# Transposes of the probabilities one unit later, a fifth probability buffer, and the first queries of a batch moved ahead of the last output product

## The diff under test

`LAG` goes from 3 to 4 and the probability buffers from 4 to 5; the value products follow one slot later. The first queries of a batch are split in two: the rope products (`first_ropes`) stand ahead of the last output product, in banks 6, 7, 0 and 1, the latent products and the transposes (`first_latents`) behind it. The wait for the last residual addition (which frees bank 5) is gone there, since the transposes use banks 4 and 3. In the first batch the products for `wvo` and ScalarE's copies of them come between the two halves, in banks 4, 5, 2 and 3. On VectorE the first rotations come ahead of the last residual addition and the normalization of the batch's output; on ScalarE the root of that normalization comes behind the copies of the latent queries.

```diff
-        prob, e = carve(r2, e, (4, SEQ))
+        prob, e = carve(r2, e, (5, SEQ))
...
-        VO_BANKS = (0, 1, 2, 3)
+        VO_BANKS = (4, 5, 2, 3)
...
-        LAG = 3
+        LAG = 4
...
-        VALUES_AT = {12: 0, 16: 1, 20: 2}
+        VALUES_AT = {13: 0, 17: 1, 21: 2}
...
+        def prob_slot(g, u):
+            return (NU * g + u) % 5
...
-            def first_queries(b):
+            def first_ropes(b):
                 g = GROUPS * b
                 pe.wait_ge(A["cq"], 3 * b + 3)
                 rope_product(g, 0, (6, 7))
-                rope_product(g, 1, (4, 5))
-                if b == 0:
-                    prep_values(pe)
+                rope_product(g, 1, (0, 1))
+
+            def first_latents(b):
+                g = GROUPS * b
                 pe.wait_ge(A["qs"], QSTEPS * g + 2)
                 latent_product(g, (6, 7))
                 pe.wait_ge(A["qs"], QSTEPS * g + TB)
+                if b == 0:
+                    pe.wait_ge(prep_out, 3 + len(VO_BANKS))
+                else:
+                    pe.wait_ge(A["res"], TB * b - 1)
+                    pe.wait_ge(A["v"], b + 1)
                 for half in range(2):
                     turned(g, 2 * half)
                     turned(g, 2 * half + 1)
-                    rope_transposes(half, 4 + half)
+                    rope_transposes(half, (4, 3)[half])
...
                 if first and at == LAG:
                     pe.wait_ge(A["qte"], 2 * (g + 1))
+                    need(pe, A["res"], TB * (g // GROUPS))
...
-            first_queries(0)
-            pe.wait_ge(prep_out, 3 + len(VO_BANKS))
+            first_ropes(0)
+            prep_values(pe)
+            first_latents(0)
...
-                slot(b * GROUPS + GROUPS - 1, NU + 4, False)
+                slot(b * GROUPS + GROUPS - 1, NU + 5, False)
...
                 if more:
                     row_values(b + 1)
+                    first_ropes(b + 1)
                 output(b, 3)
                 if more:
-                    pe.wait_ge(A["res"], TB * (b + 1))
-                    first_queries(b + 1)
+                    first_latents(b + 1)
...
         def att_scalar(act):
...
             def exps(g, u):
                 i = u // HG
                 act.wait_ge(A["max"], NU * g + u + 1)
-                need(act, A["pt"], NU * g + u - 3)
+                need(act, A["pt"], NU * g + u - 4)
...
-            first_queries(0)
+            first_ropes(0)
+            prep_values_out(act)
+            first_latents(0)
+            first_turned(0)
...
                     row_values(b + 1)
+                    first_ropes(b + 1)
+                    first_latents(b + 1)
                     norm_root(act, N1, b)
-                    first_queries(b + 1)
+                    first_turned(b + 1)
...
         def att_vector(dve, route):
...
                 residual(b, 2)
                 stats_of(b, 2)
+                if more:
+                    first_ropes(b + 1)
                 residual(b, 3)
                 stats_of(b, 3)
                 norm_variance(dve, N1, b)
                 need(dve, M["sent"], 16 * TB * TOPK * b)
                 norm_apply(dve, N1, b, xn1)
-                if more:
-                    first_ropes(b + 1)
```

More of the change, by code:

```diff
@@ L563, in transposes @@
                     last = nc.tensor.transpose(bank[TRANS[u % 2]][:, j * P:(j + 1) * P],
-                                               prob[:, u % 4, j * P:(j + 1) * P], ident)
+                                               prob[:, prob_slot(g, u), j * P:(j + 1) * P], ident)
                 last.then_inc(A["pt"], 1)
@@ L732, in qt_copy, with first_ropes, first_latents, first_turned @@
                 last.then_inc(A["qte"], 1)
[L734 to L737, removed]
+            def first_ropes(b):
+                for i, at in enumerate((6, 7, 0, 1)):
+                    q_copy(GROUPS * b, i, at)
+            def first_latents(b):
                 for p, at in enumerate((6, 7)):
[L739 to L743, removed]
+                    ql_copy(GROUPS * b, p, at)
+            def first_turned(b):
+                for half, at in enumerate((4, 3)):
+                    qt_copy(GROUPS * b, half, at)
             def exps(g, u):
@@ L747, in exps @@
                 act.wait_ge(A["max"], NU * g + u + 1)
-                need(act, A["pt"], NU * g + u - 3)
-                nc.scalar.activation(prob[:, u % 4, 0:(i + 1) * P], score_bank(g, u)[:, 0:(i + 1) * P], ACT.Exp,
+                need(act, A["pt"], NU * g + u - 4)
+                nc.scalar.activation(prob[:, prob_slot(g, u), 0:(i + 1) * P], score_bank(g, u)[:, 0:(i + 1) * P], ACT.Exp,
                                      bias=negmax[:, u:u + 1], scale=1.0,
@@ L806, in att_scalar @@
                         slot(b * GROUPS + hg, at, hg + 1 < GROUPS)
-                slot(b * GROUPS + GROUPS - 1, NU, False)
+                slot(b * GROUPS + GROUPS - 1, NU + 1, False)
                 if more:
                     squares(b + 1)
-                slot(b * GROUPS + GROUPS - 1, NU + 4, False)
+                slot(b * GROUPS + GROUPS - 1, NU + 5, False)
                 if more:
@@ L915, in normalize @@
                 i = u // HG
-                p = prob[:, u % 4, 0:(i + 1) * P]
+                p = prob[:, prob_slot(g, u), 0:(i + 1) * P]
                 dve.wait_ge(A["rr"], NU * g + u + 1)
```

## What the kernel has to compute

```python
q = rmsnorm(x @ w_qa, q_norm_w) @ w_qb            # 16 heads of 128 + 64 (rope)
kv = x @ w_kva                                    # latent 64, and one rope key of 64
kv = rmsnorm(kv_c, kv_norm_w) @ w_kvb             # k_nope, v: 16 heads of 128
q_rope = q_rope * cos + rotate_half(q_rope) * sin
k_rope = k_rope * cos + rotate_half(k_rope) * sin
scores = einsum('blhd,bmhd->bhlm', q, k) * scale  # causal mask
attn = softmax(scores, axis=-1)
out = einsum('bhlm,bmhd->blhd', attn, v)
return out.reshape(B, L, H * DV) @ w_o
```

## Where the time went without the edit

| | before |
|---|---|
| time, median of 3 runs | 1317.86 us |
| profiled execution, its own time | 1320.15 us |
| its span | 1318.3 us |
| granted TensorE clock, mean | 0.966 |
| PE busy (TensorE matmuls) | 1205.9 us, 91% |
| DVE busy (VectorE) | 816.8 us, 62% |
| ACT busy (ScalarE) | 484.7 us, 37% |
| POOL busy (GpSimd) | 376.8 us, 29% |
| attention on PE | from about 40 to 645 us of the span |

### One profiled run, no edit

How to read it: one execution, slowest core, us unless ns; L and a number is a source line. 1 busy time by engine, 2 the same in 40 slices (tenths; PEclk the granted TensorE clock), 3 DMA queues, 4 the chain that set the end, 5 groups by cost and what they waited for, 6 DMA issues and landing times.

```text
span 1318.3 us, 19610 instructions
## 1 busy us (share of the span) xinstructions
PE 1205.9 (91%) x6069; PEld 756.6 (57%) x6069; DVE 816.8 (62%) x2230; ACT 484.7 (37%) x1120; POOL 376.8 (29%) x462
## 2 busy tenths in 40 slices
PE   6799999999899989988998999999477999999988
PEld 3566556555665555555656777776235546465454
DVE  6377966887677966788443343334577686676431
ACT  2365626553455525554110111111142623516211
POOL 0153012263243504254070000112576162401200
PEclk9799998999999998999998999999688999999989
DMA  9999999999920100001226888885222021000000
GB/s 330 412 420 420 420 421 420 421 419 416 421 95 17 65 17 1 2 33 65 70 96 209 277 285 257 281 289 186 60 62 78 0 60 53 25 16 1 0 17 17
DMA packets 86624, 235.76 MB, mean 179 GB/s; under 512 B 9712, under 2 KB 20624, under 8 KB 86288
## 3 DMA queue, kind: packets, MB, share of 16 engines
q1 hardware_dynamic: 68112, 192.80, 39.2%
q0 software_dynamic: 9216, 25.18, 5.8%
q10 hardware_dynamic: 9216, 16.78, 3.3%
HBM read 66.96 MB, written 167.77 MB: 178 GB/s over the span
## 4 chain that ended last, share of the span: by engine, by line
PE 67%; DVE 22%; issue 4%; POOL 2%; ACT 2%; DMA 1%; SPq 1%; POOLq 0%; ACTq 0%; DVEq 0%
PE bank L554 5%; PE bank L1379 4%; PE bank L1401 4%; PE bank L580 4%; DVE r L918 4%; DVE negmax L907 4%; PE bank L1640 3%; PE bank L1646 3%; PE bank L563 3%; PE bank L644 3%; PE bank L1657 3%; PE bank L1410 3%; PE bank L1364 3%; PE bank L1388 2%; PE bank L490 2%
## 5 line engine op out<-in xcount | busy, mean ns | idle before, releaser
L554 PE MATMUL bank<-r 128*128 128x512 f32 (+3 forms) x512 | 189.0, 453 | 10.3 <-ACT spent L411 5.9
L749 ACT ACTIVATE r<-bank,negmax 128x128 f32<-128x128 f32 (+3 forms) x256 | 135.0, 528 | 165.8 <-DVE negmax L907 164.0
L907 DVE TENSOR_REDUCE negmax<-bank 128x1 f32<-128x128 f32 (+3 forms) x256 | 123.8, 484 | 59.1 <-PE bank L555 56.7
L563 PE MATMUL bank<-tables,r 128*128 128x128 f32 x640 | 118.6, 283 | 25.7 <-DVE r L918 24.9
L1018 POOL TENSOR_TENSOR r<-r,tables 128x256 f32<-128x256 f32 x56 | 41.1, 734 | 352.4 <-ACT r L716 346.7
L1250 POOL DMA_INDIRECT sent<-r,slots x96 | 93.5, 974 | 99.8 <-DVE slots L1165 40.1
L563 PEld LDWEIGHTS bank<-tables,r 128*128 128x128 f32 x640 | 69.7, 141 | 86.5 <-DVE r L918 58.4
L1488 DVE COPY r<-bank 128x512 f32<-128x512 f32 x64 | 41.2, 685 | 115.8 <-PE bank L1410 71.4
L918 DVE TENSOR_SCALAR r<-r,rrow 128x128 f32<-128x128 f32 (+3 forms) x256 | 109.7, 429 | 0.3
L554 PEld LDWEIGHTS bank<-r 128*128 128x128 f32 x512 | 81.4, 199 | 29.5 <-issue 18.1
L927 DVE COPY late<-bank 128x256 f32<-128x256 f32 (+1 forms) x128 | 60.4, 472 | 26.1 <-PE bank L563 26.1
(11 more groups left out here) (280 smaller groups left out, 2424.9 us busy)
## 6 DMA issues: line engine op xcount, KB each, us to landing
sent<-gath SPq DMA_DIRECT2D x8, 16384.0 KB, 93.8
r<-waT_dram SPq DMA_DIRECT2D x64, 304.0 KB, 3.5
r<-sent SPq DMA_DIRECT2D x64, 256.0 KB, 3.4
sent<-r ACTq DMA_DIRECT2D x64, 256.0 KB, 4.1
w2buf<-wcT_dram SPq DMA_DIRECT2D x64, 48.0 KB, 3.9
r<-w_o_dram SPq DMA_DIRECT2D x1, 2048.0 KB, 22.2
sent<-gath SPq DMA_DIRECT2D x2, 1024.0 KB, 60.9
out_dram<-x SPq DMA_DIRECT2D x4, 512.0 KB, 3.1
```

The costliest lines, as they stand in the source:

```text
L554: nc.tensor.matmul(at[:, 0:n], QT[g % 2][:, h, i * P:(i + 1) * P], KT[:, 0:n], start=True, stop=False)
L563: last = nc.tensor.transpose(bank[TRANS[u % 2]][:, j * P:(j + 1) * P], prob[:, u % 4, j * P:(j + 1) * P], ident)
L749: nc.scalar.activation(prob[:, u % 4, 0:(i + 1) * P], score_bank(g, u)[:, 0:(i + 1) * P], ACT.Exp, bias=negmax[:, u:u + 1], scale=1.0, acc ...
L907: nc.vector.tensor_reduce(negmax[:, u:u + 1], score_bank(g, u)[:, 0:(i + 1) * P], axis=AX.X, op=ALU.max, negate=True).then_inc(A["max"], 1)
```

## Forecast, written ahead of the run

The prediction took TensorE to bound the kernel where the change acts, its idle time being the possible gain. It summed 14 + 3.5 + 1.5 = 19 us, less about 2 us for drains: 17 us, giving 1301 us, between 1293 and 1312.

## Measured

About level: a run takes 0.15% more time than it did.

The changed kernel takes 1322.4 us (median of 42 runs, 1315.0 to 1324.75); the kernel before takes 1320.47 us in the same comparison (42 runs, 1316.12 to 1322.65). The ratio is 1.0015, with a 95% interval of 1.0008 to 1.0023: slower by 0.15%, where 1.3% faster was forecast.

What follows compares the result with a forecast made beforehand.

Steps and rivals of the forecast that it cites:

- One more unit gives VectorE a whole slot more: Between scores and transposes: slack longer than the longest 1.2 us wait, regaining half to two thirds of 24.9 us, 14 us.
- the slack would be used up: In runs of slots with routing steps, VectorE has more work than TensorE; remaining waits move to the three score banks.
- The batch ends: At the four batch ends: a longer drain, costing about 2 us in all.
- The starts: First batch: shorter wait for output weight copies, 3.5 us; three later starts: residual wait falls, rest hangs on ScalarE, 1.5 us.
- The way to the other side: Routing keeps VectorE the limit, lag gains nothing; normalization delays first maxima at three starts, 7 us: 1325 us; slower, chance 0.04.

## Afterwards

### Why the prediction was wrong, by the lag, and right on the batch starts

**The main cause.** The longer lag (the transposes of the probabilities four units behind the scores, not three) gave back none of TensorE's idle time, gathered it into longer waits, above all at the batch ends, and TensorE's clock fell to half behind them; that ate what the reordered starts won. Taken alone, the lag made the kernel 7.05 us slower (1327.58 against 1320.53 us) and the reordered starts made it 5.9 us faster (1314.59 us). Together they are 1.9 us slower.

**"One more unit gives VectorE a whole slot more", worth 14 us: this is the step that failed.** Transposes waited 24.9 us for the normalization before, and 24.1 us for the copy of an earlier transpose after; all idle time of TensorE from the first scores to the last output product went from 37.96 to 41.3 us, in the changed kernel and with the lag alone alike. The lag added 4.1 us in twelve short waits for ScalarE, 1.2 us of them for score banks, which is the kind that the prediction had foreseen. There are two reasons why the transposes gained nothing, one in the program and one in the load.

In the program, VectorE copies out unit `at - LAG` in slot `at`, and there are two banks for the transposes, so the transposes of a unit wait for the copy of the unit two before. With the lag at 3, TensorE's transposes in a slot needed what VectorE did two slots before, both a copy and a normalization. With the lag at 4, that normalization falls three slots back, but the copy moves along with the lag and is again two slots back. What was relaxed is one normalization at the end of the slot (0.48 us at full width), not a slot. The prediction named the banks of the scores, and not the two banks of the transposes.

In the load, more slack would have helped little at the batch ends. In the 5.20 us up to the end of the longest wait, 1.86 us at the end of the changed kernel's second batch, VectorE was busy for 5.17. A third bank for the transposes in the last group of each batch took the wait of 1.86 us away, and 1.44 us came back ahead of the value products; it made the last groups themselves 0.5 to 0.7 us shorter. Three routing steps of 0.85 us on VectorE, moved from slots 10, 12 and 14 of the last group to slots 4, 6 and 8, took the waits there from 0.90 and 1.86 us to one of 0.89 with the banks unchanged, and brought the kernel to 1311.95 us. With those steps moved the lag no longer mattered (1312.95 us with the short one, a difference within the spread of the runs). The prediction did say that the slack would be used up where VectorE has more work than TensorE, but it took this for a third to a half of the waits. It should have asked for the busy time of VectorE in the microseconds of the waits themselves.

**The batch ends, forecast at 2 us, cost about 6.** With the lag alone, the stretch from the last scores of a batch to its first output product came out 0.7 us longer in the first batch and 1.7 to 1.9 us in the others. In the first it is idle time, 0.9 us in place of 0.3. In the others the amount of idle time barely changed (2.59 to 2.76 us at the end of the changed kernel's second batch), but TensorE was idle for 2.75 of 5.2 us in two waits close together, and then ran at half clock for 3.4 us. With products of no use put into these waits the clock stayed full and the same stretches were 1.4 to 1.6 us shorter, and the kernel took 1318.62 us. Two more such drops in the changed kernel's trace, in the groups ahead, follow waits of 1.4 and 1.6 us for the same copy; four other waits of these sizes had none behind them.

This term was mis-sized. A longer batch end also holds work that the group ahead no longer has, so the two are best taken together, from the last group's first scores to the first output product. There the changed kernel is 0.2, 2.3, 3.8 and 2.2 us longer than the kernel before in the four batches, 8.5 us in all. With the useless products, and so at full clock, it is 0.2, 0.6, 0.5 and 0.8 us, 2.1 us in all: the forecast of 2 us fits the work and the waits, and what it left out is the clock. The prediction had the granted clock only as a mean (0.966 over the kernel, 1.00 in the two stretches that it read) and gave it no term. The Trainium skill, page "TensorE: Matmul & The Clock Gate", section "A second HAM failure mode: psum-queue depth-cycling", describes a kernel whose TensorE idles briefly and often between groups of matmuls, swings between its two clock levels and loses throughput by it. By that rule the waits had a second price, and the trace agrees (0.50 for 3.4 us behind the waits of 0.90 and 1.86 us).

**The starts, forecast at 3.5 + 1.5 = 5 us, brought 5.9.** This mechanism was right. At the first start, forecast at 3.5 us, the wait of 5.9 us for the output weights was replaced by one of 2.8 us for the turned queries. The first scores came only 1.8 us earlier (59.5 instead of 61.3 us), but this trace has 2.6 us more at half clock ahead of them; beside the trace of the lag alone, which has the old starts and as long a stretch at half clock there (17.1 us), they came 3.0 us earlier (59.52 instead of 62.53 us). Each of the three later starts became 0.7 us shorter, where 0.5 was forecast, and it is ScalarE's two copies of 2.37 us that still set them. That makes about 5 us. The rest is the clock, which was not forecast, and so far the close match of 5.9 is luck: with the reordered starts alone the first groups of the three later batches were 1.2 to 1.3 us shorter, each with about 3 us less at half clock, and a drop in the second batch and one at the end of the last took 1.0 and 1.6 us back.

**The way to the other side** was the named one in its first half: the lag gained nothing, with VectorE as the limit at the batch ends. The second half, 7 us at three starts because the batch's normalization holds back the first maxima, didn't happen. The normalization did wait 3.05 us for its root, but it ended at 351.90 us, when the first scores of the third batch were only being made (351.86 us), and so held nothing back.

### What to carry to other kernels

Before a consumer is moved back by a unit, list every semaphore that it waits for and see which of the producers move with it; the distance counts for the one that moves along, here the copy out of a bank. Then look at the busy time of the releasing engine inside the waits: if it works without pause, as here in 5.17 of 5.20 us, slack or banks mostly rename the wait, and less work or a better order on that engine helps. On TensorE a wait has a second price, the clock behind it, so short waits that are merged into longer ones can cost more than they did apart, and a batch end should be compared with its granted clock beside it.

### What the runs showed of the hardware

The granted clock depends on how the idle time lies, not only on its amount. At the ends of the last three batches about 2.6 us of idle time in four short waits left it at full speed in five of six cases (the kernel before and the one with the reordered starts alone), and about 2.7 us in two waits brought 3.4 us at half in six of six (the changed kernel and the one with the lag alone). The waits alone don't fix it either. The sixth case is the end of the last batch in the kernel with the reordered starts alone: it has the same four waits as the kernel before (0.64, 0.86, 0.53 and 0.56 us), 6.4 us earlier in the span, and its clock fell where the other's didn't:

```profile
613.20:624.10 10.90, 7.06 (x50) 3.76 (x48) 8.22 (x25) 3.01 (x9) 3.15 (x4) 1.00 0.15 51
```

```profile
606.80:619.40 12.60, 8.77 (x50) 4.43 (x48) 8.23 (x27) 3.03 (x9) 3.17 (x4) 0.86 0.13 44
```

The first line is the kernel before, the second the one with the starts alone. The same 50 matmuls take 1.7 us longer, which is as much as most of the effects studied here. What decides it is not shown. Runs of one kernel differ in the same way: of the twelve with the useless products, the fastest (1309.34 us) had a mean granted clock of 0.978 and the slowest (1326.92 us) one of 0.958.
